# Attention stage of a graph network: another order of the first rows, four banks for the first x transposes, low parts on VectorE

**Profiler page.** One profiled execution on the slowest core, in us unless ns is written; L12 is line 12 of the kernel. 1 busy time (PEld: TensorE's weight loads), 2 busy tenths in 40 slices (PEclk: granted clock), 3 DMA queues, 4 the chain that ended last, 5 costly groups with the idle time before them and its releaser, 6 DMA issues.

```text
span 1459.4 us, 19829 instructions
## 1 busy us (share of the span) xinstructions
PE 1413.4 (97%) x7301; PEld 1186.7 (81%) x7301; DVE 1020.5 (70%) x2116; ACT 756.3 (52%) x1287; POOL 46.6 (3%) x45
## 2 busy tenths in 40 slices
PE   4899999999999999999999999999999999999995
PEld 3899999999877777877777787777778777778774
DVE  4699977777737666677766677776667777544566
ACT  3798899998834344433444443344444333444422
POOL 0000000000000000000000000000000000000000
PEclk8899999999999999999999999999999999999998
DMA  6121311101251322424332342432234252001222
GB/s 216 30 73 44 102 58 52 52 38 37 87 130 37 80 73 72 116 59 144 94 76 69 79 116 58 145 87 76 70 87 116 58 145 58 12 18 29 58 54 63
DMA packets 110273, 111.96 MB, mean 77 GB/s; under 512 B 35936, under 2 KB 98144, under 8 KB 108256
## 3 DMA queue, kind: packets, MB, share of 16 engines
q1 hardware_dynamic: 109536, 110.15, 26.9%
q10 hardware_dynamic: 640, 0.52, 0.1%
HBM read 55.06 MB, written 31.46 MB: 59 GB/s over the span
## 4 chain that ended last, share of the span: by engine, by line
PE 89%; DVE 7%; ACT 2%; issue 1%; DMA 1%; POOL 0%; SPq 0%; POOLq 0%; DVEq 0%; ACTq 0%
PE upper L1065 28%; PE lower L1047 25%; PE lower L1065 18%; PE upper L362 9%; PE upper L323 4%; PE lower L335 3%; PE lower L343 1%; DVE logits L563 1%; DVE logits L557 1%; PE upper L304 1%; DMA x_in<-in_x_dram 1%; ACT pT_hi L462 0%; DVE adjT_hi L548 0%; ACT logits L445 0%; DVE late_rows L625 0%
## 5 line engine op out<-in xcount | busy, mean ns | idle before, releaser
L1047 PE MATMUL lower<-adjT_hi,state_hi 128*128 128x512 f32 x768 | 303.6, 395 | 1.7 <-issue 1.7
L1047 PE MATMUL lower<-adjT_hi,state_lo 128*128 128x512 f32 x768 | 303.7, 395 | 0.0
L1340 DVE SCALAR_TENSOR_TENSOR reset<-reset,adj_rows 128x512 f32<-128x512 f32 x96 | 66.4, 692 | 168.7 <-ACT reset L1202 168.7
L1047 PEld LDWEIGHTS lower<-adjT_hi,state_hi 128*128 128x128 f32 x768 | 144.2, 188 | 37.6 <-issue 2.0
L1047 PEld LDWEIGHTS lower<-adjT_hi,state_lo 128*128 128x128 f32 x768 | 144.2, 188 | 35.7
L1166 ACT ACTIVATE aT_hi<-lower 128x512 fp32r<-128x512 f32 x96 | 57.2, 596 | 210.9 <-PE lower L1047 210.9
L1065 PE MATMUL upper<-aT_lo,gate_hi 128*128 128x512 f32 x384 | 151.8, 395 | 0.0
L1065 PE MATMUL upper<-aT_hi,gate_hi 128*128 128x512 f32 x384 | 151.7, 395 | 0.0
L1065 PE MATMUL upper<-aT_hi,gate_lo 128*128 128x512 f32 x384 | 151.7, 395 | 0.0
L1221 ACT ACTIVATE cand<-lower,bias 128x512 f32<-128x512 f32 x96 | 66.1, 689 | 138.0 <-DVE adj_rows L1359 103.9
L1192 ACT ACTIVATE adj_rows<-upper,bias 128x512 f32<-128x512 f32 x96 | 66.1, 689 | 133.2 <-PE upper L1065 130.3
(11 more groups left out here) (141 smaller groups left out, 3228.5 us busy)
## 6 DMA issues: line engine op xcount, KB each, us to landing
state_rows<-late_rows SPq DMA_DIRECT2D x256, 64.0 KB, 2.0
state_rows<-x_rows SPq DMA_DIRECT2D x8, 1024.0 KB, 7.3
adj_rows<-x_turned_rows SPq DMA_DIRECT2D x64, 128.0 KB, 3.4
x_in<-in_x_dram SPq DMA_DIRECT2D x7, 1024.0 KB, 5.3
x_rows<-x_rows SPq DMA_DIRECT2D x7, 1024.0 KB, 5.6
adj_rows<-late_rows SPq DMA_DIRECT2D x112, 64.0 KB, 2.0
out_dram<-x_rows SPq DMA_DIRECT2D x7, 1024.0 KB, 4.5
mixed_rows<-mixed SPq DMA_DIRECT2D x12, 512.0 KB, 2.7
```

The costliest lines, as they stand in the source:

```text
L1047: last = nc.tensor.matmul(lower[q][:, :], w, m, start=(i == 0), stop=(i == len(prods) - 1))
L1340: nc.vector.scalar_tensor_tensor(out=reset[:, o, :], in0=reset[:, o, :], scalar=1.0, in1=hT[s][:, o, half(c)], op0=ALU.add, op1=ALU.mult). ...
```

**Timings so far.**

- time, median of 3: 1461.07 us (1460.89 to 1461.43)
- profiled execution: 1461.3 us, span 1459.4 us
- PE busy: 1413.4 us (97%)
- PE weight loads (PEld) busy: 1186.7 us (81%)
- DVE busy: 1020.5 us (70%)
- ACT busy: 756.3 us (52%)
- mean granted TensorE clock: 0.988
- PE's share of the chain that ended last: 89%

**Reference program.**

```python
# attention, per batch
h = x @ W
s1 = h @ a1; s2 = h @ a2
e = leaky_relu(s1[:, None] + s2[None, :], 0.2) * mask      # mask = adj
att = softmax(e, axis=-1)
h2 = elu(att @ h + beta * h)
x = layernorm(x + h2)
# gated layer, three steps, h starts at x
av = concat([adj @ h, adj @ h])
z = sigmoid(lin(av, w3) + lin(h, u3))
r = sigmoid(lin(av, w4) + lin(h, u3))
hv = tanh(lin(av, w5) + lin(r * h, u5))
h = (1 - z) * h + z * hv
out = layernorm(x + h)
```

**Modification.**

- In batch 0 the four x transposes go to four banks, in the order half by half, and each s2 row product waits only for its half. 44 matmuls of the negative identity run before them.
- The loads of a and beta are issued by ScalarE; the adjacency loads wait until the weights and x have landed, and the second batch's x is loaded before the fourth of them.
- The weight columns, W's high part and the first four tiles have another order on PE, ACT and DVE.
- beta times the identity is computed once, and so one instruction per tile is gone.
- The transposed probabilities of a tile span two PSUM banks in one tensor, read by one instruction instead of two. From batch 2 on, the low parts of tiles 1, 3, 4, 5, 6 and 7 are one subtraction on DVE, out of PSUM, and TensorE's two matmuls for them are gone.
- Before it writes into `mixed`, the first mix of a half in batches 1 and 2 waits for the earlier batch's rows.

```diff
-    pT_bank = [[shared.lower[2 * k + j][:, :].rearrange("p (t m) -> p t m", t=PER_BANK) for j in range(2)] for k in range(2)]
+    pT_bank = [shared.lower_banks[:, 2 * k:2 * k + 2, :].rearrange("p j (t m) -> p (j t) m", t=PER_BANK) for k in range(2)]
...
+    WARM = 44
...
+    LO_VECTOR = (1, 3, 4, 5, 6, 7)
+    LO_SCALAR = tuple(t for t in range(NT) if t not in LO_VECTOR)
+
+    LO_FROM = 2
+
+    def by_vector(b, it):
+
+        return it in LO_VECTOR and not (isinstance(b, int) and b < LO_FROM)
...
+    FIRST_BANKS = [*prep_bank, shared.lower[0], shared.lower[1]]
+
+    def prep_out(b, r):
+
+        return FIRST_BANKS[r][:, :] if b == 0 and r < XT else prep_bank[r % 2]
...
         sp.dma_start(W_ext[:, :, 0:FEAT], W.rearrange("(k p) f -> p k f", p=P)).then_inc(weights_loaded, 16)
-        sp.dma_start(a_row, a.rearrange("n o -> o n").to_broadcast([P, 2 * FEAT])).then_inc(weights_loaded, 16)
-        sp.dma_start(beta_col[:, :], beta.rearrange("(o n) -> o n", o=1).to_broadcast([P, 1])).then_inc(weights_loaded, 16)
-
         for half in range(HALVES):
             tiles = slice(half * PER_BANK, (half + 1) * PER_BANK)
             sp.dma_start(x_in[:, tiles, :], x_tiles[0][:, tiles, :]).then_inc(first_x_loaded[half], 16)
...
+        sp.wait_ge(weights_loaded, 32)
+        sp.wait_ge(first_x_loaded[1], 16)
         for t in range(NT):
+            if t == 3:
+                load_x(1)
             sp.dma_start(adj_rows[:, t, :], adj[t * P:(t + 1) * P, :]).then_inc(adj_loaded[t], 16)
-        load_x(1)
...
 
-            out = prep_bank[r % 2]
-            if r >= 2 or not (isinstance(b, int) and b == 0):
+            out = prep_out(b, r)
+            if r >= XT or b:
 
                 pe.wait_ge(prep_hi, USES * b + r - 1)
                 lo = lo_count(r - 2) if r >= 2 else r - 1
                 pe.wait_ge(prep_lo, LOS * b + lo)
             if r < XT:
-                k, half = divmod(r, HALVES)
+                half, k = divmod(r, KC)
...
-            if r == XT:
-
-                pe.wait_ge(prep_hi, USES * b + XT)
-                pe.wait_ge(prep_lo, LOS * b + XT)
+            if XT <= r < XT + ROW:
+
+                pe.wait_ge(prep_hi, USES * b + KC * (r - XT + 1))
+                pe.wait_ge(prep_lo, LOS * b + KC * (r - XT + 1))
...
-                pe.wait_ge(pT_lo_ready, 2 * NT * b + 2 * it - 2)
+                pe.wait_ge(*low_part(b, it - 2))
+            for t in range(NT):
+                last = nc.tensor.matmul(pT_bank[it % 2][:, t, :], probs[it % 2][:, t * P:(t + 1) * P], ident[:, :],
+                                        start=(t % PER_BANK == 0), stop=False, is_transpose=True, skip_group_check=True)
+            last.then_inc(pT_ready, 1)
+
+        def subtract_high(b, u, it):
+
+            if by_vector(b, it):
+                return
+            pe.wait_ge(pT_hi_ready, NT * b + it + 1)
             for j in range(2):
-                for t in range(PER_BANK):
-                    cols = slice((j * PER_BANK + t) * P, (j * PER_BANK + t + 1) * P)
-                    last = nc.tensor.matmul(pT_bank[it % 2][j][:, t, :], probs[it % 2][:, cols], ident[:, :],
-                                            start=(t == 0), stop=False, is_transpose=True, skip_group_check=True)
-                last.then_inc(pT_ready, 1)
-
-        def subtract_high(b, u, it):
-
-            for j in range(2):
-                pe.wait_ge(pT_hi_ready, 2 * NT * b + 2 * it + j + 1)
-                nc.tensor.matmul(pT_bank[it % 2][j][:, :, :], minus_ident[:, :], pT_hi[it % 2][:, j * PER_BANK:(j + 1) * PER_BANK, :],
-                                 start=False, stop=True, skip_group_check=True).then_inc(pT_rest, 1)
+                blocks = slice(j * PER_BANK, (j + 1) * PER_BANK)
+                last = nc.tensor.matmul(pT_bank[it % 2][:, blocks, :], minus_ident[:, :], pT_hi[it % 2][:, blocks, :],
+                                        start=False, stop=True, skip_group_check=True)
+            last.then_inc(pT_rest, 1)
...
         def mix(b, u, it, following):
 
-            if it == 0:
+            if it == 0 and b:
                 pe.wait_ge(prep_lo, LOS * b + LOS)
-            pe.wait_ge(pT_lo_ready, 2 * NT * b + 2 * it + 2)
+            pe.wait_ge(*low_part(b, it))
             if started(b, it):
 
                 pe.wait_ge(mixed_ready, NT * b + it - 1)
             prods = split_products([(pT_hi[it % 2][:, j, :], pT_lo[it % 2][:, j, :], h_hi[u][:, j, :], h_lo[u][:, j, :])
                                     for j in range(NT)])
             for n, (w, m) in enumerate(prods):
+                if b == 0 and it == 0 and n % 3 == 0:
+                    pe.wait_ge(prep_lo, XT + n // 3 + 1)
...
         pe.wait_ge(ident_ready, 1)
-        for r in range(USES):
+        pe.wait_ge(minus_ready, 1)
+        for _ in range(WARM):
+            nc.tensor.matmul(shared.lower[3][:, 0:P], minus_ident[:, :], minus_ident[:, :], start=True, stop=True)
+        for r in range(11):
             if r == XT:
                 pe.wait_ge(W_ready, 1)
+            if r == XT + ROW:
+                pe.wait_ge(W_ready, 2)
             prep(0, 0, r)
-            if r == 11:
-                turn_probs(0, 0, 0)
-        pe.wait_ge(minus_ready, 1)
+        turn_probs(0, 0, 0)
+        prep(0, 0, 11)
         subtract_high(0, 0, 0)
+        prep(0, 0, 12)
         turn_probs(0, 0, 1)
+        prep(0, 0, 13)
         for b in range(BATCHES):
             steps(b, b % 2, range(NT), b < BATCHES - 1)
 
...
-            src = prep_bank[r % 2]
...
 
                 act.wait_ge(mix_ready, NT * b + it - 1)
-            for j in range(2):
-                act.wait_ge(pT_ready, 2 * NT * b + 2 * it + j + 1)
-                nc.scalar.activation(pT_hi[it % 2][:, j * PER_BANK:(j + 1) * PER_BANK, :], pT_bank[it % 2][j][:, :, :],
-                                     ACT.Copy).then_inc(pT_hi_ready, 1)
+            act.wait_ge(pT_ready, NT * b + it + 1)
+            nc.scalar.activation(pT_hi[it % 2][:, :, :], pT_bank[it % 2], ACT.Copy).then_inc(pT_hi_ready, 1)
 
         def low_probs(b, u, it):
-            for j in range(2):
-                act.wait_ge(pT_rest, 2 * NT * b + 2 * it + j + 1)
-                nc.scalar.activation(pT_lo[it % 2][:, j * PER_BANK:(j + 1) * PER_BANK, :], pT_bank[it % 2][j][:, :, :],
-                                     ACT.Copy).then_inc(pT_lo_ready, 1)
+            if by_vector(b, it):
+                return
+            act.wait_ge(pT_rest, subtracted(b, it))
+            nc.scalar.activation(pT_lo[it % 2][:, :, :], pT_bank[it % 2], ACT.Copy).then_inc(pT_lo_scalar, 1)
...
+        act.dma_start(a_row, a.rearrange("n o -> o n").to_broadcast([P, 2 * FEAT])).then_inc(weights_loaded, 16)
+        act.dma_start(beta_col[:, :], beta.rearrange("(o n) -> o n", o=1).to_broadcast([P, 1])).then_inc(beta_loaded, 16)
         act.wait_ge(ident_zero, 2)
         nc.scalar.activation(table_scrap[:, :], minus_half[:, :], ACT.Exp)
 
-        for r in range(7):
+        prep(0, 0, 0)
+        prep(0, 0, 1)
+        act.wait_ge(wa_ready, 4)
+        nc.scalar.activation(W_hi[:, :, :], W_ext[:, :, :], ACT.Copy).then_inc(W_hi_ready, 1)
+        for r in range(2, 7):
             prep(0, 0, r)
         score(0, 0, 0)
         prep(0, 0, 7)
@@ -521,17 +565,17 @@
         prep(0, 0, 8)
         exponentials(0, 0, 0)
         prep(0, 0, 9)
+        prep(0, 0, 10)
         score(0, 0, 2)
-        prep(0, 0, 10)
+        high_probs(0, 0, 0)
+        prep(0, 0, 11)
         exponentials(0, 0, 1)
-        prep(0, 0, 11)
-        high_probs(0, 0, 0)
+        prep(0, 0, 12)
+        low_probs(0, 0, 0)
+        prep(0, 0, 13)
         score(0, 0, 3)
-        prep(0, 0, 12)
+        high_probs(0, 0, 1)
         exponentials(0, 0, 2)
-        prep(0, 0, 13)
-        low_probs(0, 0, 0)
-        high_probs(0, 0, 1)
         for b in range(BATCHES):
             steps(b, b % 2, range(NT), b < BATCHES - 1)
 
...
+        def low_probs(b, u, it):
+
+            if not by_vector(b, it):
+                return
+            dve.wait_ge(pT_hi_ready, NT * b + it + 1)
+            nc.vector.tensor_tensor(pT_lo[it % 2][:, :, :], pT_bank[it % 2], f32(pT_hi[it % 2][:, :, :]),
+                                    ALU.subtract).then_inc(pT_lo_vector, 1)
...
         def add_self(b, u, it):
 
             block = probs[it % 2][:, it * P:(it + 1) * P]
+            if isinstance(b, int) and b == 0 and it == 0:
+                dve.wait_ge(beta_ready, 1)
             dve.wait_ge(probs_ready, NT * b + it + 1)
-            nc.vector.tensor_tensor(self_weight[:, u, it:it + 1], row_sum[:, u, it:it + 1], beta_col[:, 0:1], ALU.mult).then_inc(weight_ready, 1)
+            nc.vector.scalar_tensor_tensor(out=block, in0=beta_ident[:, :], scalar=row_sum[:, u, it:it + 1], in1=block,
+                                           op0=ALU.mult, op1=ALU.add).then_inc(self_added, 1)
             nc.vector.reciprocal(inv_sum[:, u, it:it + 1], row_sum[:, u, it:it + 1]).then_inc(inv_ready, 1)
```

(122 more changed lines are left out.)

**Estimate beforehand.** The prediction took TensorE to bound most of the kernel, with batch 1 VectorE's. It summed -13 - 1 - 9.6 + 2 - 1.5 = -23 us to 1438 us, between 1429 and 1447.

**After the run.** Faster: a run takes 0.91% less time than it did.

The changed kernel takes 1447.93 us (median of 4, 1446.13 to 1449.49) against 1460.98 us before: a ratio of 0.9909, interval 0.9898 to 0.9921. It is 13 us faster, and lies 0.9 us above the upper end of the forecast range (1447 us).

A forecast was written before the change was run, and what follows sets the result against it.

The forecast's parts named there:

- The start: Up to the first mix, at 46.07 us before: earlier first logits and an earlier first self weight, together about -13 us.
- I estimate the first logits 6 to 8 us earlier: In the start: warmed row products at full clock, x landing sooner, transposes not sharing two banks; logits at 23.32 us before.
- the other half of the argument: In the start: VectorE adds the first self weight before the second mask, taking some more of the 22.8 us.
- Batches 0 and 1: Batch 1 is VectorE's, 42.80 of 44 us busy; it loses one tiny instruction per row tile: -1 us.
- Batches 3 to 6: Six subtractions go from TensorE to VectorE, both then at 41 us busy: 2.4 us a batch, -9.6 in all.
- Batch 2: VectorE still normalises batch 1 there, and its added subtractions lengthen that: +2 us.
- Batch 7: ScalarE loses six low parts, which VectorE takes beside its gate work: -1.5 us.
- Other side: Full VectorE delivers late, batches 2 to 7 each 4 us longer (+24), start returns only 10: 1475 us; slower given 0.04.

**Why the prediction was right in direction and missed its range.**

The forecast was 1438 us (1429 to 1447); measured were 1447.93 us.

**Main cause of the measured gain: the new order of the first tiles.** In the profiled executions the changed kernel has gained 9.8 us when it reaches the row products (the 12 matmuls that make s2 for the next batch) in the third step of batch 0, 3.9 us from there to the gated stage, and 1.5 us in the gated stage, where TensorE's first 64 matmuls take 15.19 us, not 16.73, at another clock (granted 1.00 at its beginning, not 0.54). The 3.9 us are what is left of larger terms with opposite signs. From batch 0's row products to the gated stage, all at full clock, it takes:

| kernel | us |
|---|---|
| before | 345.7 |
| changed, transposed probabilities read in two halves as before, no low part moved | 342.9 |
| changed, both banks read by one instruction, no low part moved | 348.6 |
| the changed kernel (low parts on VectorE from batch 2 on) | 341.9 |
| changed, low parts on VectorE in batches 3 to 6 alone | 338.1 |

The joined read costs 5.7 us and the moved low parts give back 6.7. By medians the kernel with halves and no low part moved takes 1447.55 us, the one with the joined read and no low part moved 1455.62 us, the changed kernel 1447.93 us. These also hold a clock that differs between executions, by up to 3.2 us ahead of batch 0's row products, so how closely the first and the last agree is partly luck.

Against the forecast, in profiled executions:

| term | forecast | measured |
|---|---|---|
| start, to batch 0's row products | -13 | -9.8 |
| batches 0 and 1, from there to batch 2's | -1 | -0.4 |
| batch 2, from its row products to batch 3's | +2 | +2.5 |
| batches 3 to 5, to batch 6's row products | -7.2 | -6.1 |
| batches 6 and 7, to the gated stage | -3.9 | +0.1 |
| gated stage | 0 | -1.5 |
| sum | -23.1 | -15.1 |

Two steps of the prediction failed: its start was over-sized, and its sum had no term for the joined read.

**The start (-13 forecast) was over-sized: -9.8 us when the third step of batch 0 reaches the row products for the next batch.** And this execution was a lucky one: two others of the same start, from runs that differ from the changed kernel only in batches 2 to 7, were there at 53.60 and 54.92 us, not 51.74, which makes it -7.9 and -6.6. The failed step is "I estimate the first logits 6 to 8 us earlier": they came 2.5 us earlier. x landed no sooner (9.21 us in the run without warming, 9.29 before), and the warming held the transposes back to 11.33 us. The very first row products started at 16.04 us against 15.84 before, and only their faster pace showed (2.9 us for the 12, not 5.3). Without the warming the kernel takes 1447.34 us: it gives nothing. What carried the start was the other half of the argument, the order behind the first logits. From logits to first mix it took 14.4 us (35.27 - 20.83), not 22.4 (45.72 - 23.32). With the first self weight put back behind the third mask, all else as changed, the time rises by 4.5 us to 1452.41 us, and the first mix opens 5.2 us later than in an execution with equally late first logits (42.39 against 37.17 us). The rest of these 8 us is not taken apart: the other new orders, a first mix that now starts before all of h is ready, and the clock have a share in it.

**Batches 0 and 1 (-1).** One tiny instruction fewer per tile: VectorE's busy time from batch 1's row products to batch 2's fell by 1.2 us (44.70 against 45.88 us) in the kernel with halves and no low part moved, and this stretch from 47.0 to 45.8 us. With the one before it, it takes 90.5 us (44.75 + 45.75), not 92.8 (45.80 + 47.02): -2.3 us. That the one instruction is the whole reason is argued, since the two kernels differ in more. In the changed kernel it takes 92.5 us, as the joined read (1.1 us) and batch 2's first low parts on VectorE (0.9 us) take that back.

**Batches 3 to 6 (-2.4 each): the mechanism was right, a cost was missing.** TensorE loses six subtractions, VectorE gains six instructions of 1.21 us and stands at 37.9 of 41.9 us, as a near balance. Three full rounds, from the third step of batch 3 to that of batch 6, gained 2.0 to 2.1 us each against before. Against the same kernel with the joined read and unmoved low parts they gained 2.7 us (44.57 to 41.90). The sum had no term for the joined read: ScalarE starts its copy when all eight transposes are done, not four. With no low part moved, that costs 0.6 to 0.7 us a batch and 2.05 us from the third step of batch 6 to the gated stage. The chain there holds eight transposes (0.89 us) where halves have four (0.45 us). The run with halves has the copy of the high part, the subtraction and the copy of the low part in halves again; the chain points at the first of them, and they were not tried one by one. What the joined read costs once the low parts are on VectorE was not measured. The Trainium skill, page "PSUM — Partial Sum Buffer", section "PSUM bank collisions raise a hardware error", has PSUM guarded by bank (and quadrant), not by address; by that rule a read of two banks comes behind the writers of both. Here it is the kernel's own semaphore that makes ScalarE wait for them, and what the chip would do without it no run shows.

**Batch 2 (+2).** Right: +2.5 us (46.5 against 44.0 from the third step of batch 2 to that of batch 3). 0.6 us of it come from the joined read, with which it takes 44.6 us before any low part is moved. With low parts on VectorE in batches 3 to 6 alone, this stretch takes 43.6 us and the kernel 1444.82 us, 3.1 us less than the changed kernel: the low parts are the cause. That VectorE still normalises batch 1 there fits its busy time (43.7 of 46.5 us).

**Batch 7 (-1.5).** Wrong: nothing. From the row products in batch 6's third step to the gated stage it takes 77.2 us whether VectorE or ScalarE makes batch 7's low parts, and 77.1 us before. This stretch also holds most of batch 6, for which 2.4 us were forecast. Against 78.6 us with the joined read and no low part moved, the moved ones of batch 6 do save 1.4 us; the joined read takes more than that, as the kernel with halves and no low part moved has 76.6 us. A step there goes round by transposes, ScalarE's copy, its copy of the adjacency and TensorE's next turn, so ScalarE's saving is off that loop in part, and VectorE with its gate work bounds the first of these steps.

**Other side.** The rival, that a nearly full VectorE lengthens every batch from 2 on by 4 us, came true in batch 2 alone, at 2.5 us.

What stays open: whether the changed kernel would be faster still with halves for its high parts was not tried, and how VectorE's and ScalarE's loops share the bound in batch 7 is read from the chain, not tested. Why the kernel before starts the gated stage at the lower clock is open too.

**What to carry to other kernels.**

Merging two instructions that read PSUM into one saved 0.06 us here and put off the start by 0.44 us, until all of the writers were done: count the writers that come onto the path. Here that cost 5.7 us over the attention stage. In a start, look first at which instruction of an in-order queue stands ahead of the one that opens the next stage; here one self weight put back behind two more tiles' masks cost 4.5 us, and 44 warming matmuls gave nothing. When a change bundles parts, run the bundle without each: two of these took +5.7 and -6.7 us and nearly cancelled. And where the start runs at a clock that differs between executions, compare the stages behind it, from one landmark to another, before the medians: from batch 0's row products to the gated stage the changed kernel, the one without warming and the one with the late self weight all took 341.9 us.

**What was not expected of the hardware.**

The same instructions ran at a different clock in different executions of the same start. Windows (columns as above) of 30 to 35 and 40 to 45 us, first of the changed kernel, then of the kernel with low parts in batches 3 to 6 alone, identical up to there:

```profile
30.00:35.00 5.00, 4.46 (x30) 3.74 (x29) 3.73 (x11) 4.21 (x7) 0.00 (x0) 0.92 0.02 0
...
40.00:45.00 5.00, 5.00 (x42) 4.78 (x41) 3.99 (x8) 5.00 (x8) 0.00 (x0) 1.00 0.00 0
```

```profile
30.00:35.00 5.00, 4.86 (x25) 4.27 (x24) 3.48 (x10) 3.87 (x7) 0.00 (x0) 0.69 0.01 0
...
40.00:45.00 5.00, 5.00 (x29) 4.81 (x30) 4.38 (x10) 4.02 (x6) 0.00 (x0) 0.66 0.01 2
```

TensorE stood at the lower of its levels (1.2 of 2.4 GHz) for part of three of these four stretches, after it had waited 3.52 us for VectorE to take the second tile's h out of PSUM (until 25.36 us in the one, 26.92 in the other). The row products of batch 0's third step came at 51.74 us in the one and at 54.92 us in the other, a spread of 3.2 us in which the clock is the only difference seen; a third execution of the same start had 53.60 us. The changed kernel's four times spread over 3.4 us; those of the kernel before over 0.9 us beside them, but over up to 3.9 us beside the other runs. The Trainium skill, page "TensorE: Matmul & The Clock Gate", section "Part 1: The HAM clock gate", says that the moment at which the clock rises differs from run to run; these traces agree, as the row products that start at 16.04 us run at the faster pace from the first in the one and only from about the ninth of 12 in the other.

Nor does the granted clock tell of the warming: it reads 1.00 from 2 to 22 us, while the 44 warming matmuls took 0.22 us each (9.62 / 44), where transposes of the same 128 columns take 0.11 us later on (0.87 us for eight), and the eight transposes at 13.05 us took 1.38 us in one execution and 1.91 us in another. There the durations are to be believed.
